# Split second expert product: high and low parts of activations and weights, six PSUM banks for the row tiles, norm weights applied to the rows

### What is the reference?

```python
z = 2.0 * buf                                    # (8 experts, rows, 192)
z = z * rsqrt(mean(z * z, axis=-1, keepdims=True) + EPS)
z = z * norm_w[:, None, :]                       # norm_w: (8, 192)
gu = einsum('ecd,ehd->ech', z, w13)              # first product, hidden width 2 x 512
g, u = split(gu, 2, axis=-1)
y = buf + ALPHA * einsum('ech,edh->ecd', silu(g) * u, w2)   # second product
out = (cw[:, None] * y_tok).reshape(N, TOP_K, Dx).sum(axis=1)
```

### What was edited?

Activations and `w2` are split like the operands of the first product: ScalarE writes the high part, VectorE the low. The two parts of `w2` lie side by side, so that one matmul of the high activations covers 2 x 192 columns; a second matmul adds the low activations by the high weights (192 columns) to the first half. VectorE adds the two halves while it weighs the second (`add_up`). Each of the six row tiles has a PSUM bank of its own, four of them shared with the hidden tiles. The norm weights move from the `w13` parts to the rows, and the subtraction for the low part of `w13` moves from VectorE to GpSimd for all experts but the first. The loads of `w2` have one raw buffer.

```diff
         ps_z = [bank[0], bank[1]]
         ps_g = [bank[2], bank[3]]
         ps_u = [bank[4], trio[:, 0, :]]
-        ps_y = [trio[:, 1, :], trio[:, 2, :]]
+        ps_y = [ps_g[0], ps_u[0], ps_g[1], ps_u[1], trio[:, 1, :], trio[:, 2, :]]
         c_in = sem("c_in")
         wT_in = [sem(f"wT_in{i}") for i in range(2)]
...
                              w13T[bass.ds(e * D + TAIL, P), HID:2 * HID]
                              .rearrange("(c p) n -> p c n", p=TAIL)).then_inc(we_in[u], 16)
                 sp.dma_start(w_r[TAIL:P, 2, :], w13T[bass.ds(e * D, TAIL), HID:2 * HID]).then_inc(we_in[u], 16)
-                need(sp, ffn_done, SJ * (e - 1))
-                sp.dma_start(w2_s[u][:, :, :],
-                             w2T[bass.ds(e * HID, HID), :].rearrange("(c p) d -> p c d", p=P)).then_inc(w2_in[u], 16)
+            def load_w2(e):
+                need(sp, w2_split, e)
+                sp.dma_start(w2_r[:, :, :],
+                             w2T[bass.ds(e * HID, HID), :].rearrange("(c p) d -> p c d", p=P)).then_inc(w2_in, 16)
             def load_rows(e, u):
                 need(sp, z_turned, 4 * (e - 1))
...
             scatter(16)
             scatter(17)
-            def add_rows(e, u):
+            def weights_lo(e, u):
+                apart(pool)
+                need(pool, added, 16 * SJ * (e - 1))
+                for i in range(THIRDS):
+                    apart(pool)
+                    pool.wait_ge(w_hi, THIRDS * e + i + 1)
+                    pool.tensor_tensor(w_lo_s[u][:, i, :], w_r[:, i, :], w_hi_s[u][:, i, :].bitcast(F32),
+                                       ALU.subtract).then_inc(w_split, 1)
+                    apart(pool)
+                    pool.wait_ge(w_split, THIRDS * e + i + 1)
+            def add_rows(e, u, last=False):
+                if not last:
+                    weights_lo(e + 1, 1 - u)
+                apart(pool)
                 need(pool, added, 16 * SJ * e)
                 pool.wait_ge(si_ready, e + 1)
                 for j in range(SJ):
...
             leads(4)
             def z_hi_out(e, i):
-                act.wait_ge(z_turned, 4 * e + i + 1)
+                turned = in_register(act, 4 * e + i + 1)
+                apart(act)
+                act.wait_ge(z_turned, turned)
                 cols = slice(i // 2 * MOV, (i // 2 + 1) * MOV)
                 src = ps_z[i % 2]
-                act.activation(z_hi_s[:, i % 2, cols], src[:, 0:MOV], ACT.Copy)
+                act.activation(z_hi_s[:, i % 2, cols], src[:, 0:MOV], ACT.Copy, scale=nw[:, i % 2, bass.ds(e, 1)])
                 mine, other = (slice(TAIL, P), slice(0, TAIL)) if i % 2 else (slice(0, TAIL), slice(TAIL, P))
-                act.activation(z_hi_s[other, 2, cols], src[mine, 0:MOV], ACT.Copy).then_inc(z_hi, 1)
+                act.activation(z_hi_s[other, 2, cols], src[mine, 0:MOV], ACT.Copy,
+                               scale=nw[mine, i % 2, bass.ds(e, 1)]).then_inc(z_hi, 1)
             def w_hi_out(e, u, i):
                 if i == 0:
                     act.wait_ge(we_in[u], 16 * 3 * (half_of(e, u) + 1))
                     need(act, u_done, 8 * (e - 1))
-                act.activation(w_hi_s[u][:, i, :], w_r[:, i, :], ACT.Copy, scale=nw[:, i, bass.ds(e, 1)]).then_inc(w_hi, 1)
+                act.activation(w_hi_s[u][:, i, :], w_r[:, i, :], ACT.Copy).then_inc(w_hi, 1)
+            def w2_hi_out(e, u):
+                act.wait_ge(w2_in, 16 * (e + 1))
+                need(act, ffn_done, SJ * (e - 1))
+                act.activation(w2_x[u][:, :, 0, :], w2_r[:, :, :], ACT.Copy).then_inc(w2_hi, 1)
+            def a_hi_out(e, s):
+                sh, m = s // HC, s % HC
+                act.wait_ge(a_ready, 8 * e + s + 1)
+                need(act, ffn_done, SJ * e)
+                act.activation(act_hi[:, m, sh * MOV:(sh + 1) * MOV], act_f[s % 2][:, :], ACT.Copy).then_inc(a_hi, 1)
             def silus(e, s0, s1):
                 for s in range(s0, s1):
                     act.wait_ge(g_done, 8 * e + s + 1)
                     need(act, a_ready, 8 * e + s - 1)
-                    act.activation(silu_g[s % 2], ps_g[s % 2][:, 0:MOV], ACT.Silu).then_inc(silu_ready, 1)
+                    act.activation(silu_g[s % 2][:, :], ps_g[s % 2][:, 0:MOV], ACT.Silu).then_inc(silu_ready, 1)
             def weigh(e, u, j):
                 if j == 0:
                     act.wait_ge(wslot_ready, e + 1)
                     need(act, added, 16 * SJ * (e - 1))
                 act.wait_ge(ffn_done, SJ * e + j + 1)
-                act.activation(yo[u][:, j, :], ps_y[j % 2][0:SP_, 0:D], ACT.Copy,
-                               scale=wslot[u][:, j:j + 1]).then_inc(y_ready, 1)
+                act.activation(yo[u][:, j, :], ps_y[j][0:SP_, 0:D], ACT.Copy,
+                               scale=wslot[u][:, j:j + 1]).then_inc(y_begun, 1)
             def act_expert(e, u, last=False):
                 for s in range(2 * HC):
                     silus(e, s, s + 1)
-                    if not last and 0 < s <= THIRDS:
-                        w_hi_out(e + 1, 1 - u, s - 1)
+                    if s:
+                        a_hi_out(e, s - 1)
+                    if not last and s in (1, 3, 5):
+                        w_hi_out(e + 1, 1 - u, s // 2)
+                    if not last and s == 4:
+                        w2_hi_out(e + 1, 1 - u)
                 for half in range(2):
                     if not last:
                         z_hi_out(e + 1, 2 * half)
+                    if half == 0:
+                        a_hi_out(e, 2 * HC - 1)
+                    if not last:
                         z_hi_out(e + 1, 2 * half + 1)
                     for j in range(half * (SJ // 2), (half + 1) * (SJ // 2)):
                         weigh(e, u, j)
...
             def w_lo_out(e, u, i):
                 dve.wait_ge(w_hi, THIRDS * e + i + 1)
-                dve.scalar_tensor_tensor(w_lo_s[u][:, i, :], w_r[:, i, :], nw[:, i, bass.ds(e, 1)],
-                                         w_hi_s[u][:, i, :].bitcast(F32), ALU.mult, ALU.subtract).then_inc(w_split, 1)
+                dve.tensor_tensor(w_lo_s[u][:, i, :], w_r[:, i, :], w_hi_s[u][:, i, :].bitcast(F32),
+                                  ALU.subtract).then_inc(w_split, 1)
             def z_lo_out(e, half):
                 for i in (2 * half, 2 * half + 1):
                     cols = slice(i // 2 * MOV, (i // 2 + 1) * MOV)
-                    dve.wait_ge(z_hi, 4 * e + i + 1)
+                    made = in_register(dve, 4 * e + i + 1)
+                    apart(dve)
+                    dve.wait_ge(z_hi, made)
                     src = ps_z[i % 2]
                     mine, other = (slice(TAIL, P), slice(0, TAIL)) if i % 2 else (slice(0, TAIL), slice(TAIL, P))
-                    dve.tensor_tensor(z_lo_s[:, i % 2, cols], src[:, 0:MOV], z_hi_s[:, i % 2, cols].bitcast(F32),
-                                      ALU.subtract)
-                    dve.tensor_tensor(z_lo_s[other, 2, cols], src[mine, 0:MOV], z_hi_s[mine, i % 2, cols].bitcast(F32),
-                                      ALU.subtract).then_inc(z_split, 1)
+                    dve.scalar_tensor_tensor(z_lo_s[:, i % 2, cols], src[:, 0:MOV], nw[:, i % 2, bass.ds(e, 1)],
+                                             z_hi_s[:, i % 2, cols].bitcast(F32), ALU.mult, ALU.subtract)
+                    dve.scalar_tensor_tensor(z_lo_s[other, 2, cols], src[mine, 0:MOV], nw[mine, i % 2, bass.ds(e, 1)],
+                                             z_hi_s[mine, i % 2, cols].bitcast(F32), ALU.mult,
+                                             ALU.subtract).then_inc(z_split, 1)
+            def add_up(e, u, j):
+                dve.wait_ge(y_begun, SJ * e + j + 1)
+                dve.scalar_tensor_tensor(yo[u][:, j, :], ps_y[j][0:SP_, D:2 * D], wslot[u][:, j:j + 1], yo[u][:, j, :],
+                                         ALU.mult, ALU.add).then_inc(y_ready, 1)
             def slot_values(e, u):
...
             def products(e, s0, s1):
                 for s in range(s0, s1):
-                    sh, m = s // HC, s % HC
-                    if m == 0:
-                        need(dve, ffn_done, SJ * (e - 1) + SJ // 2 * (sh + 1))
                     dve.wait_ge(silu_ready, 8 * e + s + 1)
                     dve.wait_ge(u_done, 8 * e + s + 1)
-                    dve.tensor_tensor(act_h[:, m, sh * MOV:(sh + 1) * MOV], silu_g[s % 2], ps_u[s % 2][:, 0:MOV],
-                                      ALU.mult).then_inc(a_ready, 1)
+                    need(dve, a_split, 8 * e + s - 1)
+                    dve.tensor_tensor(act_f[s % 2][:, :], silu_g[s % 2][:, :], ps_u[s % 2][:, 0:MOV], ALU.mult).then_inc(a_ready, 1)
+            def a_lo_out(e, s):
+                sh, m = s // HC, s % HC
+                dve.wait_ge(a_hi, 8 * e + s + 1)
+                need(dve, ffn_done, SJ * e)
+                cols = slice(sh * MOV, (sh + 1) * MOV)
```

(90 more changed lines are left out.)

### What does the profiler show before the change?

One profiled execution on the slowest core, in us unless ns is written; L12 is line 12 of the kernel. 1 busy time (PEld: TensorE's weight loads), 2 busy tenths in 40 slices (PEclk: granted clock), 3 DMA queues, 4 the chain that ended last, 5 costly groups with the idle time before them and its releaser, 6 DMA issues.

```text
span 383.5 us, 9811 instructions
## 1 busy us (share of the span) xinstructions
PE 350.9 (91%) x3485; PEld 300.5 (78%) x3485; DVE 202.0 (53%) x644; ACT 179.3 (47%) x460; POOL 147.9 (39%) x144
## 2 busy tenths in 40 slices
PE   4899999999999999993779999999999999999950
PEld 4899967767676677672249999999999999999950
DVE  0455656265586658677837545463555544454300
ACT  0151062445556656635544655555555656544220
POOL 3001075010173272387700361808163453618081
PEclk9999999999999999998699999999999999999995
DMA  6955897000011120111287473754546564604131
GB/s 204 275 159 183 292 363 157 2 2 2 2 56 33 54 65 13 64 65 54 73 196 211 93 151 84 140 105 91 130 52 135 91 139 92 89 0 48 11 39 19
DMA packets 28915, 38.66 MB, mean 101 GB/s; under 512 B 4339, under 2 KB 19987, under 8 KB 28883
## 3 DMA queue, kind: packets, MB, share of 16 engines
q1 hardware_dynamic: 17695, 28.98, 26.7%
q0 software_dynamic: 8640, 8.06, 13.4%
q10 hardware_dynamic: 2548, 1.19, 1.3%
HBM read 23.00 MB, written 15.22 MB: 100 GB/s over the span
## 4 chain that ended last, share of the span: by engine, by line
PE 85%; DMA 4%; POOL 2%; issue 2%; DVE 2%; ACT 1%; SPq 0%; POOLq 0%; DVEq 0%
PE bank L1225 23%; PE trio L1237 16%; PE bank L1025 9%; PE bank L1058 8%; PE bank L1080 6%; PE trio L1095 5%; PE bank L1106 5%; PE bank L1207 3%; PE bank L1074 3%; DMA hold<-xT 2%; PE bank L1121 2%; PE bank L1122 2%; POOL slots L475 1%; PE trio L1035 1%; POOL out L502 1%
## 5 line engine op out<-in xcount | busy, mean ns | idle before, releaser
L502 POOL DMA_INDIRECT out<-hold,si x48 | 76.0, 1583 | 108.5 <-ACT hold L676 99.1
L1237 PE MATMUL trio<-w_s,hold 128*120 128x192 f32 x384 | 65.0, 326 | 0.0
L1225 PE MATMUL bank<-z_hi_s,w_hi_s 64*128 64x360 f32 x192 | 62.9, 328 | 0.3 <-DVE hold L985 0.3
L1225 PE MATMUL bank<-z_lo_s,w_hi_s 64*128 64x360 f32 x192 | 62.1, 323 | 0.0
L1225 PE MATMUL bank<-z_hi_s,w_lo_s 64*128 64x360 f32 x192 | 62.0, 323 | 0.0
L1237 PEld LDWEIGHTS trio<-w_s,hold 128*120 128x120 f32 x384 | 61.8, 183 | 0.2 <-issue 0.2
L669 ACT ACTIVATE hold<-bank 128x360 f32<-128x360 f32 x64 | 30.1, 471 | 53.7 <-PE bank L1225 53.7
L1025 PE MATMUL bank<-wT_s,hold 128*128 128x192 f32 x216 | 39.2, 344 | 6.8 <-DMA hold<-xT 6.8
L1025 PEld LDWEIGHTS bank<-wT_s,hold 128*128 128x128 f32 x216 | 37.9, 203 | 7.1 <-issue 5.4
L475 POOL DMA_INDIRECT slots<-zrow,slot_at x36 | 36.3, 1009 | 10.8 <-issue 9.5
L791 DVE TENSOR_TENSOR ed<-trio,decay 72x864 f32<-72x864 f32 x32 | 33.7, 1052 | 7.6 <-PE trio L1095 7.6
(11 more groups left out here) (146 smaller groups left out, 740.6 us busy)
## 6 DMA issues: line engine op xcount, KB each, us to landing
hold<-xT SPq DMA_DIRECT2D x18, 384.0 KB, 3.1
slots<-zin SPq DMA_DIRECT2D x1, 4728.0 KB, 15.8
zin<-slots SPq DMA_DIRECT2D x16, 277.0 KB, 5.0
w_r<-w13T SPq DMA_DIRECT2D x8, 384.0 KB, 4.6
w_s<-w2T SPq DMA_DIRECT2D x8, 384.0 KB, 4.8
w_r<-w13T SPq DMA_DIRECT2D x8, 256.0 KB, 4.8
out<-h SPq DMA_DIRECT2D x3, 384.0 KB, 2.9
w_r<-w13T SPq DMA_DIRECT2D x8, 128.0 KB, 4.7
```

The source lines that it names most:

```text
L502: pool.indirect_dma_start(out=out, in_=yo[u][:, j, :], in_offset=None, out_offset=bass.IndirectOffsetOnAxis(ap=si[u][:, j:j + 1], axis=0), ...
L1225: mm_g = pe.matmul(ps_g[s % 2][:, 0:MOV], w[lower, c, mine], z[lower, c, cols], **ends)
L1237: mm = pe.matmul(ps_y[j % 2][0:SP_, 0:D], act_h[:, c, j * SP_:(j + 1) * SP_], w2_s[u][:, c, :], start=(c == 0), stop=(c == HC - 1))
```

### What were the times without the change?

| | |
|---|---|
| median of 3 runs | 386.1 us (385.09 to 386.66) |
| the profiled execution | 385.29 us |
| its span | 383.5 us |
| mean granted TensorE clock | 0.973 |
| TensorE busy | 350.9 us (91%) |
| TensorE weight loads | 300.5 us (78%) |
| VectorE busy | 202.0 us (53%) |
| ScalarE busy | 179.3 us (47%) |
| GpSimd busy | 147.9 us (39%) |
| chain of waits: TensorE | 85% |

### Faster or slower?

New time over old: 1.0383, so slower.

The changed kernel takes 399.86 us (median of 4 runs, 398.09 to 403.36) against 385.6 us (384.31 to 386.66) for the kernel before: a ratio of 1.0383, 95% interval 1.0335 to 1.0431. It is slower by 14 us; its profiled execution, the fastest of the four, took 398.09 us with a span of 396.3 us. In one kernel further down, the one without the norm weights, two of twelve runs were slow (393.23 and 394.85 us, at a mean granted clock of 0.939): its median and range hold them, its ratio doesn't.

A forecast was written before the change was run, and what follows sets the result against it. TensorE's work was taken to bound each expert. Seven experts saving 0.3 to 1.0 us each, less 0.3 us at the end, gave 2 to 7 us saved: 381 us likeliest, range 372 to 400.

The forecast's parts named there:

- TensorE's work sets the length of an expert, with one small wait for ScalarE: Experts from about 215 us on: no gap on TensorE, so its work sets their length; ScalarE adds about 0.5 us wait.
- 0.3 us behind the last expert: After the last expert, which ends on six indirect DMAs: the added VectorE step was priced at 0.3 us.
- the pair of float32r matmuls takes 273 to 303 ns: Second product: two float32r matmuls replace each float32 one, about 173 ns for 384 columns and 100 to 130 for 192.
- The 130 ns taken from the turns as its upper bound: Second product's 192-column matmul: at most 130 ns, the pace at which turns of 120 columns start.
- The strongest way to the slower side: Second product: 192-column float32r matmul at old float32 pace, 336 ns; pair 509 ns, 4.2 us more an expert, about 415 us.
- the cheaper second product saves TensorE 0.8 to 1.5 us an expert: Second product of each expert: matmul pairs of 273 to 303 ns for the old matmuls save 0.8 to 1.5 us.
- The 336 ns taken for an old matmul: Second product before the change: 8.06 us for 24 float32 matmuls of 192 columns, read as 336 ns each.
- ScalarE falls 0.85 us behind in the hidden tiles and costs 0.5 us an expert: Hidden tiles: added copies put ScalarE some 0.85 us behind by tile 5; about 0.35 us slack leaves about 0.5 us wait.

### Why was the prediction wrong?

The forecast was faster, 381 us, with a range of 372 to 400; the kernel is slower, 399.86 against 385.6 us. That this lies just inside the range is luck: what the range's slower side was meant for did not happen, as said below.

**That TensorE's work sets the length of an expert, with one small wait for ScalarE.** That TensorE's work does was true of the kernel before, where TensorE had no gap from 215 to 355 us. The prediction carried it over to the changed kernel, and this is the step that failed. It priced the copies added to ScalarE, but put at nothing both VectorE's new work in the experts (eight subtractions of 0.53 us, one of 0.95 us, six additions of 0.41 us in each; it had only 0.3 us behind the last expert) and what GpSimd does to VectorE. In its place the runs showed TensorE waiting for VectorE between the halves of the second product, 1.1 to 1.5 us in each of six experts.

**The main cause of the slowdown** is GpSimd's subtraction for the low part of `w13`, which reads SBUF at the moment when VectorE subtracts two SBUF operands just ahead of the last hidden tile's product. VectorE's low part of `w2` took 2.04 us there and 0.95 us with GpSimd idle; the low parts of the rows came late, and TensorE waited 0.83 + 0.71 us in four experts and about 1.1 us in two before it had turned the second half of the next rows. With GpSimd's subtraction cut to 8 columns, VectorE's instructions untouched, the kernel took 387.27 us instead of 399.86; with the subtraction moved back to VectorE, 387.06 us; with GpSimd left alone and `w2`'s low part one hidden tile earlier, 387.76 us. These three kernels bring back 12 to 13 of the 14 us. The first leaves work out; the other two keep all of it. Two of the experts lost 1.5 to 2 us more as TensorE's granted clock fell to 0.57 and 0.62 for 4 us behind these waits; in the profiles of those three kernels it stays at 1.00 from 215 to 355 us. The profile is that of the fastest run, with a span 12.8 us longer than before.

**That the pair of float32r matmuls takes 273 to 303 ns.** Right in the sum, 0.19 + 0.09 = 0.28 us, as two small misses cancel: the wide matmul takes 0.19 us where 0.173 was forecast, the narrow one 0.09 us where 0.10 to 0.13 was. The narrow matmul, for which no row stood before, thus takes half the time of the 384 columns. The 130 ns taken from the turns as its upper bound were too high even for the turns: 0.78 us for six holds the modelled end of the last, and start to start they take 0.62 / 6 = 0.10 us. The strongest way to the slower side, a narrow matmul at the old float32 pace of 336 ns, did not happen; the slower side came by a way the prediction had not named.

**That the cheaper second product saves TensorE 0.8 to 1.5 us an expert.** Right at its lower end: three row tiles went from 3.90 us (277.14 to 281.04) to 3.43 us (278.22 to 281.65, subtraction back on VectorE), 0.94 us for six. The 336 ns taken for an old matmul (8.06 us for 24) were too high, as 8.06 us includes the modelled end of the last; start to start it is 3.90 / 12 = 325 ns.

**That ScalarE falls 0.85 us behind in the hidden tiles and costs 0.5 us an expert.** Wrong: the hidden tiles take 12.13 us with the change (292.51 to 304.64) against 12.07 before (285.65 to 297.72). The copy of 768 columns took 0.84 us, not 1.0, and that of 512 columns 0.62 instead of 0.72 us without its scale; only the copy of 360 columns was longer than forecast, 0.50 instead of 0.47 us. The loss is not in the hidden tiles but between the halves of the second product, where the prediction had not looked.

**Why the saving doesn't show even without the collision.** With GpSimd's subtraction back on VectorE, the six turns between the halves of the second product take 1.59 us (281.65 to 283.24) instead of 0.62 (281.04 to 281.66): 0.97 us against the 0.94 us saved, and an expert lasts 21.28 us instead of 21.25. VectorE now stands at the boundary with `w2`'s low part, the last product, a low activation part and four low parts of the rows in a row, while TensorE arrives sooner than before. With ScalarE's last copy of activations moved behind the copies of the rows, an expert took 21.08 us and the kernel 386.28 us. With that copy in its old place but without the norm weights on the rows (VectorE 0.53 instead of 0.59 us each, ScalarE 0.47 instead of 0.56), an expert fell to 20.84 us (276.42 to 297.26) and the kernel to 384.52 us. The six turns still take 1.15 us there; no run removed this rest. Outside the loop there is one more loss: the turns for expert 1 start 1.1 us later. VectorE makes the low part of the first expert's `w2` (0.95 us, from 203.21) ahead of its first product, and TensorE waits 1.60 us for that product. It wasn't tried alone.

### What carries over to other kernels?

Before work is moved to an idle engine, ask which instructions of its neighbours read the same memory at that moment, not how busy it is: here GpSimd had the time (busy for 45% of the span), and its subtraction doubled the length of VectorE's low part of `w2`, from 0.95 to 1.89 us on average. When the bottleneck's work is cut, price the engines that feed it at the place where they hand over: VectorE was busy for two thirds of the time and still late at the one boundary that counted. The order of the instructions on an engine is a cheap cure: one operation moved by one hidden tile brought back 12 us.

### What did the runs show of the hardware?

- VectorE and GpSimd exclude each other when VectorE subtracts two SBUF operands and GpSimd does too: an operation on 8 columns lasted 1.25 us as it ended with GpSimd's (at 282.29 and 282.27 us). The recorded duration includes that wait, and nothing in the profile's waits names it; it is seen by comparing the mean of one form between kernels (1.89 against 0.96 us for 128x768). With one of VectorE's inputs in PSUM they don't exclude each other: the product kept its 0.53 us wholly inside a GpSimd subtraction.
- GpSimd needs 1.29 us for a subtraction of 128x512 float32, VectorE 0.69 us.
- Waits of 0.83 and 0.71 us, with two short groups of turns around them, were followed by a granted clock of 0.57 and 0.62 in two of the experts and by 1.00 in two others with the same waits. In the kernel with `w2`'s low part cut to 2 columns even 1.02 and 0.71 us were followed by 1.00. What decides between them these runs do not show.
